# The rotary tables of a layer made tile by tile on GpSimd, in place of once per layer

**Profile.** How to read it: one execution, slowest core, us unless ns; L and a number is a source line. 1 busy time by engine, 2 the same in 40 slices (tenths; PEclk the granted TensorE clock), 3 DMA queues, 4 the chain that set the end, 5 groups by cost and what they waited for, 6 DMA issues and landing times. The chain is left out here.

```text
span 623.7 us, 15909 instructions; the slowest of 8 cores (615.5 to 623.7 us)
## 1 busy us (share of the span) xinstructions
PE 521.8 (84%) x6460; PEld 362.3 (58%) x6460; DVE 466.4 (75%) x737; ACT 427.8 (69%) x755; POOL 351.0 (56%) x203
## 2 busy tenths in 40 slices
PE   3357779999989999899998999899998675688864
PEld 2123356666667666577666666676666563464533
DVE  3645777888878998788888888788985315889933
ACT  3243467888878898688887888788986533176853
POOL 0066787776678767766777766787672101134420
PEclk9977789999999999999999999999998775788757
DMA  4910000420004221121123221000200003000010
GB/s 104 296 68 2 5 14 19 95 54 19 19 33 96 53 57 53 31 80 46 49 53 95 53 58 27 28 17 19 57 19 19 18 1 77 1 0 2 2 30 16
DMA packets 15193, 27.80 MB, mean 45 GB/s; under 512 B 4112, under 2 KB 8208, under 8 KB 14352
## 3 DMA queue, kind: packets, MB, share of 16 engines
q1 hardware_dynamic: 15120, 26.79, 16.6%
HBM read 20.36 MB, written 0.13 MB: 33 GB/s over the span
## 5 line engine op out<-in xcount | busy, mean ns | idle before, releaser
L891 POOL TENSOR_TENSOR wa_qks<-wa_qkn,wa_tab_s 128x512 f32<-128x512 f32 x96 | 147.9, 1563 | 87.7 <-DVE wa_qkn L765 87.7
L897 POOL TENSOR_TENSOR wa_qkc<-wa_qkc,wa_qks 128x1024 f32<-128x1024 f32 x48 | 113.1, 2356 | 28.3 <-DVE wa_qkc L774 24.4
L759 DVE TENSOR_REDUCE wa_ssq<-wa_sq 128x16 f32<-128x1024 f32 x48 | 58.4, 1216 | 45.8 <-ACT wa_sq L640 45.8
L670 ACT ACTIVATE wa_band<-wa_probT 32x512 f32<-32x512 f32 x96 | 60.2, 628 | 27.6 <-DVE wa_probT L801 25.8
L774 DVE TENSOR_TENSOR wa_qkc<-wa_qkn,wa_tab_c 128x1024 f32<-128x1024 f32 x48 | 73.5, 1531 | 0.9
L497 PE MATMUL wa_ps_q<-st_qkv,XS 128*128 128x512 f32 x96 | 52.8, 677 | 8.0 <-DVE XS L835 3.2
L553 PE MATMUL wa_ps_vo<-wa_band,wa_v_sb 128*64 128x128 f32 x768 | 54.3, 285 | 0.4 <-ACT wa_band L670 0.4
L508 PE MATMUL wa_ps_vo<-st_qkv,XS 128*128 128x512 f32 x96 | 51.6, 619 | 2.2 <-ACT wa_v_sb L645 2.2
L901 POOL TENSOR_TENSOR wa_prob<-wa_prob,wa_srec 128x1024 f32<-128x1024 f32 x24 | 45.8, 1909 | 13.2 <-DVE wa_srec L794 13.2
L567 PE MATMUL wa_ps_t<-wa_o_sb,st_o 128*128 128x128 f32 x384 | 49.8, 286 | 1.4 <-ACT wa_o_sb L676 1.4
L640 ACT ACTIVATE wa_sq<-wa_ps_q 128x1024 f32<-128x1024 f32 x24 | 24.6, 1026 | 38.1 <-PE wa_ps_q L497 38.1
(11 more groups left out here) (182 smaller groups left out, 1125.3 us busy)
## 6 DMA issues: line engine op xcount, KB each, us to landing
st_qkv<-in_w_qkv SPq DMA_DIRECT2D x6, 1024.0 KB, 7.2
wa_band<-wa_probT SPq DMA_DIRECT2D x96, 64.0 KB, 2.0
st_qkv<-in_w_qkv SPq DMA_DIRECT2D x6, 512.0 KB, 4.6
st_o<-in_w_o SPq DMA_DIRECT2D x6, 512.0 KB, 5.1
st_up<-in_w_up SPq DMA_DIRECT2D x6, 384.0 KB, 3.9
st_down<-in_w_down SPq DMA_DIRECT2D x6, 192.0 KB, 3.8
st_gain<-in_qk_gain SPq DMA_DIRECT2D x6, 128.0 KB, 3.3
X<-in_x SPq DMA_DIRECT2D x4, 64.0 KB, 2.9
```

The costliest lines, as they stand in the source:

```text
L670: act.activation(band[rows, n % 2, wd], probT[rows, n % 2, 1], ACT.Copy).then_inc(band_own, 1)
L759: dve.tensor_reduce(ssq[:, x, :], sq[:, x], AX.X, ALU.add).then_inc(ssq_done, 1)
L891: last = pool.tensor_tensor(qks[:, x, :, to], qkn[:, x, :, src], table, ALU.mult)
L897: pool.tensor_tensor(qkc[:, x], qkc[:, x], qks[:, x], ALU.add).then_inc(rotated, 1)
```

**Timings so far.**

| | before |
|---|---|
| median of 3 runs (lowest, highest) | 627.67 us (624.18, 640.68) |
| the profiled execution's own time | 625.81 us |
| its span (slowest core, core 7) | 623.7 us |
| spans of the eight cores | 615.5 to 623.7 us |
| TensorE matmul busy | 521.8 us (84%) |
| VectorE busy | 466.4 us (75%) |
| ScalarE busy | 427.8 us (69%) |
| GpSimd busy | 351.0 us (56%) |
| GpSimd, the twelve table instructions | 7.7 + 7.7 us |
| VectorE idle ahead of the transpose (line 801), for GpSimd's line 901 | 14.1 us, 8 times |

**Computes.**

```python
for i in range(DEPTH):                      # DEPTH = 6
    x = attn_layer(shift_tokens(x), Wqkv[i], q_scale[i], k_scale[i], Wo[i]) + x
    x = ffn_layer(shift_tokens(x), ln_g[i], ln_b[i], W1[i], b1[i], W2[i], b2[i]) + x
...
def attn_layer(x, Wqkv, qs, ksc, Wo):
    q, k, v = jnp.split(x @ Wqkv, 3, -1)    # 16 heads of 64
    q = l2norm(q) * qs
    k = l2norm(k) * ksc
    q = q * cos * scale + rotate_half(q) * sin * scale
    k = k * cos / scale + rotate_half(k) * sin / scale
    out = local_attention(q, k, v)          # windows of 32 tokens, softmax
    return out @ Wo
```

**Patch.** Before, `make_tables(layer)` made the tables of all four tiles of a layer, 512 elements per partition in each of two instructions, at the end of every cycle m with m % 4 = 3. After, `make_tables(first, count)` makes `count` tiles' parts; all four of layer 0 are made ahead of the pipeline as before, and from cycle 1 on each cycle makes the part of tile m+3, 128 elements per partition in each of two instructions, in 20 cycles. The semaphore `tables` now counts tiles and not layers, and its waits are changed to suit; the part of a buffer that is overwritten waits for the cosine products of the tile that used it eight tiles earlier.

```diff
@@ weights of a layer, on the DMA queue
                     if step == 0:
-                        sp.wait_ge(tables, layer - 1)
+                        sp.wait_ge(tables, TILES * (layer - 1))
@@ cosines, VectorE
-                    dve.wait_ge(tables, lay(n) + 1)
+                    dve.wait_ge(tables, n + 1)
@@ GpSimd
-                def make_tables(layer):
+                def make_tables(first, count):
+
+                    layer, par, at = lay(first), lay(first) % 2, slice(first % TILES, first % TILES + count)
                     pool.wait_ge(st.tables_w, 32)
                     pool.wait_ge(st.gain_w[layer % 2], 16 * (layer // 2 + 1))
-                    par = layer % 2
-                    wait(pool, cosined, 2 * TILES * (layer - 1))
-                    shape = [P, TILES, 2, HD]
-                    pool.tensor_tensor(tab_c[:, par], st.cos_t[:, :, :, :],
+                    wait(pool, cosined, 2 * (first + count - 2 * TILES))
+                    shape = [P, count, 2, HD]
+                    pool.tensor_tensor(tab_c[:, par, at], st.cos_t[:, at, :, :],
                                        st.gain[:, par, 0].unsqueeze(1).broadcast_to(shape), ALU.mult)
-                    pool.tensor_tensor(tab_s[:, par], st.sin_t[:, :, :, :],
-                                       st.gain[:, par, 1].unsqueeze(1).broadcast_to(shape), ALU.mult).then_inc(tables, 1)
+                    pool.tensor_tensor(tab_s[:, par, at], st.sin_t[:, at, :, :],
+                                       st.gain[:, par, 1].unsqueeze(1).broadcast_to(shape), ALU.mult).then_inc(tables, count)
@@ sines, GpSimd
-                    pool.wait_ge(tables, lay(n) + 1)
+                    pool.wait_ge(tables, n + 1)
@@ period, GpSimd
-                    if live(m) and m % TILES == TILES - 1 and lay(m) + 1 < DEPTH:
-                        make_tables(lay(m) + 1)
-
-                make_tables(0)
+                    if m and live(m + 3):
+                        make_tables(m + 3, 1)
+
+                make_tables(0, TILES)
```

**Effect.** Change in run time: -1.0%.

The change makes the kernel 1.0% faster: 620.43 us (median of 7) against 627.67, ratio 0.9896 with a 95% interval of 0.9876 to 0.9916. Against a mean of 626.3 us for before that is 6.5 us less, 5.3 to 7.8 by the interval. Two of the seven executions of either kernel took 637 to 641 us, in those of after with one die at a lower clock (0.88, the other cores at 0.91 to 0.93), and the comparison leaves them out.

A forecast was written before the change was run, and what follows sets the result against it. The prediction took VectorE to set the 24 attention cycles, its transpose waiting for GpSimd's scaling. Saving 9.5 us and adding 4.4 gave about 5 us less, from 627.67 to 622.5 us, range 616 to 629.

The forecast's parts named there:

- The main cause: In windowed attention's pipelined cycles, GpSimd's tables delay the scaling VectorE's transpose awaits; 2.46 us exceeds 0.56 slack by 1.90.
- That the five tables cost 9.5 us before: Five attention cycles with tables each grow by the whole 1.90 us excess; the change gives back 9.5 us.
- That VectorE sets the cycle, with hardly an idle gap: In the 24 pipelined attention cycles, VectorE was claimed to set the cycle length, being almost never idle.
- The cost of the small instructions: Two 128-element GpSimd instructions in twenty cycles: 0.44 us each, 0.8 both; 0.2 us shows per cycle, 4 to 4.5 in all.
- The strongest way to the other side: Small GpSimd instructions hardly cheaper than 734 ns: 0.8 us over slack, twenty times, 16 us against 9.5; 634 us, no separate chance.
- The sum: Whole kernel: 9.5 - 4.4 = about 5 us less, from 627.67 to about 622.5 us, under 1%.
- the rest of the kernel is not touched: Outside the pipelined attention cycles' table work, the prediction claimed no effect and put no term in the sum.

**Why the prediction was right, and where a term was off.**

**The main cause.** VectorE's transpose of the probabilities waits for a scaling that GpSimd reaches only after the tables. GpSimd's slack there is 0.56 us in every cycle. A table of four tiles (2.46 us) used the slack of one cycle and stretched that cycle by 1.90 us, once in four; a part of one tile (0.83 us) uses the slack of its own cycle and stretches it by 0.27 us. In the 16 cycles between the transposes of tiles 5 and 21, which ran at the full clock on all cores, the four tables cost 7.6 us before (290.6 against a floor of 283.0) and fourteen parts 3.7 after (286.7). That is 3.9 us less, and it is all that the mechanism gave: in the filling of the pipeline ahead of them, on cores at the full clock, both kernels took 88.7 to 88.9 us. That the place is the cause, and not GpSimd's work, is shown by the kernel before with its tables moved behind the scaling: the same instructions, as long as before, and those 16 cycles took 283.0 us, as much as with no tables in the cycles at all (283.0).

**That the five tables cost 9.5 us before.** 9.0 were measured. Four cost 1.90 us each. The first falls in the filling of the pipeline and cost 1.4: the interval between the transposes of tiles 1 and 2 took 21.11 us, and 19.68 with the tables moved behind the scaling, at the same clock of 0.95; on cores at 1.00 it was 19.46 to 19.47 and 18.04.

**That VectorE sets the cycle, with hardly an idle gap.** This step was misread, though the sum did not suffer. In every cycle VectorE waits 1.6 us for ScalarE's squares of the projected q, which it sums just ahead of the transpose. In the kernel with the tables moved behind the scaling it was busy for 15.6 us of a cycle of 17.7, and TensorE for 17.5. The rows are of the kernel before; the first two rows are VectorE's, of an ordinary cycle and of the next with tables; the third is TensorE's, behind that late transpose:

```profile
309.49 1.22 DVE L759 TENSOR_REDUCE wa_ssq<-wa_sq 128x16 f32<-128x1024 f32 x1 [1.60 <-ACT wa_sq L640]
327.18 1.22 DVE L759 TENSOR_REDUCE wa_ssq<-wa_sq 128x16 f32<-128x1024 f32 x1 [1.59 <-ACT wa_sq L640]
332.15 0.49 PE L572 MATMUL wa_ps_t<-wa_x,st_centre 128*128 128x128 f32 x2 [1.63 <-DVE wa_x L808]
```

The slack of 0.56 us exists because of this wait: without its 1.6 us VectorE would come to the transpose before the scaling ends. And VectorE does not make up a late transpose out of its 1.6 us, since the delay is passed on. TensorE waits 1.63 us for what VectorE makes behind the transpose, ScalarE makes the next squares only after waiting 1.39 us for TensorE's projection, and VectorE's next wait for the squares is 1.60 us again. So the whole 1.90 us shows in the cycle, as the prediction said, by a loop over three engines and not by one that is always busy. Which part of that loop would have to be shortened to lower the floor of 17.68 us was not tested.

**The cost of the small instructions.** The prediction drew a line through two instructions of another block (734 ns for 256 elements, 1323 for 512) down to 0.44 us for 128 elements; they took 463 ns, and both together with their overlap 0.83 us, not 0.8. The part over the slack was 0.27 us a cycle. The prediction took 0.2, where its own 0.8 - 0.56 is 0.24, and put twenty of them at 4 to 4.5 us; 5.1 were measured (3.7 in the 16 cycles, and 1.4 in the filling, where cores at the full clock took 88.8 us and 87.4 with tables behind the scaling). A small miss of a length is a large miss of the excess when most of the length lies within the slack.

The Trainium skill, page GPSIMD Engine Reference, section Elementwise — side-by-side cycle accounting, gives about 2.6 cycles for each element of a two-input operation, and the section Specifications a clock of 1.2 GHz: 2.17 ns an element, as an estimate. The trace agrees: from 463 ns for 128 elements to 1280 for 512 it is 2.13 ns an element.

**The strongest way to the other side**, small instructions hardly cheaper than 734 ns and so a kernel at 634 us, did not come: 256 elements took 730 ns, 128 took 463.

**The sum.** About 5 us less was predicted and 6.5 measured, but the mechanism gave 3.9. With its two terms as measured, 9.0 and 5.1 in place of 9.5 and 4.4, the sum would have been 3.9; the other 2.6 us are not in it at all. That the time came out within about 2 us of the 622.5 predicted therefore says little of the terms. What missed is the sentence that the rest of the kernel is not touched, taken to mean that the rest takes the same time. The time is that of the slowest of eight cores, and outside the 16 steady cycles a core's time goes with when its clock is lowered. In the two profiled executions the slowest core took 623.7 us before and 616.1 after. Of these 7.6 us 3.9 are in the 16 steady cycles. Another 1.65 us is the filling of the pipeline (90.47 against 88.82) and 1.45 the last interval between transposes (15.11 us at a clock of 0.92 against 13.67 at 1.00); the other stretches (0.8 more, 1.4 less) make up the rest. Over all the executions compared whose cores are on record:

| | executions | 16 steady cycles | mean of all cores | mean of the slowest core |
|---|---|---|---|---|
| before | 7 | 290.6 us | 619.7 us | 624.4 us |
| one tile each cycle, ahead of the scaling (the change) | 5 | 286.7 us | 615.4 us | 618.0 us |
| two tiles every second cycle, ahead of the scaling | 4 | 288.7 us | 619.6 us | 621.4 us |
| four tiles every fourth cycle, behind the scaling | 4 | 283.0 us | 612.3 us | 614.6 us |
| one tile each cycle, behind the scaling | 4 | 283.0 us | 612.0 us | 613.8 us |
| no tables in the cycles (five layers' gains left out) | 4 | 283.0 us | 611.7 us | 614.1 us |

(The steady cycles are those of one profiled execution of each. The executions of the change were made apart from the rest; the kernel before averaged 626.3 us beside them and 626.5 beside the others.) The mean over the cores fell by 4.3 us with the change and the slowest core by 6.4. That the first lies close to the 3.9 of the mechanism is in part luck. With two tiles every second cycle the steady cycles fell by 1.9 us, the mean over the cores by 0.1 and the slowest core by 3.0. With the tables behind the scaling 9.0 us of mechanism showed as 7.4 on the mean and 9.8 on the slowest core. So either of these columns can be some 2 us away from the mechanism, and the steady cycles are what it is read from.

Whether the change itself makes the lower clock rarer outside the steady cycles, or the timing of these executions happened to, was not tested. Between the last two transposes all eight cores after took 13.7 us, and four of eight before took 15.0 to 15.1; but the kernel with four tiles behind the scaling took 15.0 to 15.1 us there on all eight, and it is the faster one. So of the 6.5 us 3.9 are the mechanism and about 2.6 are not (1.4 to 3.9 by the interval of the result). Single intervals show the clock as a part of these, and its cause stays open.

**What to carry to other kernels.**

On an engine that is only sometimes waited for, find the one instruction that another engine waits for, and read its slack in an ordinary cycle. Here work ahead of it was free up to the slack and was paid in full beyond it, for three sizes. Before splitting such work into small parts, look for a gap in the same engine's cycle behind that instruction: here moving the tables there gained all of the 9.0 us that they cost, and splitting them in the old place 3.9. On eight cores the slowest one counts, and its time can move by as much as the mechanism for another reason. So take a mechanism's worth from stretches that ran at the same clock in both kernels, and neither from the slowest core nor from the mean over the cores alone.

**What the runs showed of the hardware.**

VectorE's cosine product with two inputs from on-chip memory (line 774) took two times in each cycle from the fifth tile on: 1.23 us for q and about 1.81 for k. After, the two rows of VectorE:

```profile
301.22 1.81 DVE L774 TENSOR_TENSOR wa_qkc<-wa_qkn,wa_tab_c 128x1024 f32<-128x1024 f32 x1
...
311.36 1.23 DVE L774 TENSOR_TENSOR wa_qkc<-wa_qkn,wa_tab_c 128x1024 f32<-128x1024 f32 x1
```

and GpSimd's sine products beside them:

```profile
299.44 2.50 POOL L892 TENSOR_TENSOR wa_qks<-wa_qkn,wa_tab_s 128x512 f32<-128x512 f32 x2
...
311.41 2.31 POOL L892 TENSOR_TENSOR wa_qks<-wa_qkn,wa_tab_s 128x512 f32<-128x512 f32 x1 [3.25 <-DVE wa_qkn L765]
```

At 301.22 GpSimd was already at work (its two instructions ran from 299.44 to 301.94) and VectorE's instruction took 0.6 us longer; at 311.36 VectorE began 0.05 us first, and GpSimd's took 2.31 us where two of them otherwise take 2.50. In both pairs the one that came second paid. The Trainium skill, page SBUF — State Buffer, section Who interferes with whom, says that a VectorE instruction with two SBUF inputs contends with a GpSimd instruction that reads SBUF, and that the order of issue decides which of them is held up; the trace agrees, 1.81 against 1.23 us and 2.31 against about 1.27. The tables met none of this in either place: the parts of one tile took 463 ns ahead of the scaling and 460 behind it, and those of four tiles 1.28 and 1.27 us, beside VectorE's reductions and its transpose. So engines that hinder each other elsewhere in the cycle are no reason to expect it of the instruction that one moves.
